# A two-layer kernel on eight cores: a last down projection in its own bank, a projection made a strand of its own, and a new order of steps

**Trace summary.** The page is one execution under the profiler, slowest core; times in us unless marked ns, Lnnn a source line. Parts: engine busy times, 40 slices in busy tenths (PEclk is TensorE's granted clock), DMA queues, the critical chain, the costliest instruction groups (busy, mean ns, idle before and its releaser), DMA issues. The chain is left out here.

```text
span 198.5 us, 3881 instructions; the slowest of 8 cores (196.3 to 198.5 us)
## 1 busy us (share of the span) xinstructions
PE 185.4 (93%) x1379; PEld 127.5 (64%) x1379; DVE 132.0 (66%) x390; ACT 115.8 (58%) x234; POOL 57.3 (29%) x86
## 2 busy tenths in 40 slices
PE   6999999999999999899999999999989987999860
PEld 2442534644443665497787889999854877899760
DVE  3467857778889998649555436867566886376245
ACT  0368616878998666893989996232211266264510
POOL 0507101677489263430220100030011062300510
PEclk9999999999999999999999999999999999999997
DMA  7899563404134123013000000000000003200111
GB/s 116 268 352 332 183 177 97 125 1 130 13 119 125 20 109 94 35 15 116 0 0 5 0 0 0 3 2 0 0 0 3 0 26 101 61 28 30 39 26 53
DMA packets 7138, 13.94 MB, mean 70 GB/s; under 512 B 872, under 2 KB 5328, under 8 KB 6864
## 3 DMA queue, kind: packets, MB, share of 16 engines
q1 hardware_dynamic: 6864, 13.17, 22.7%
q0 software_dynamic: 256, 0.52, 0.9%
HBM read 11.88 MB, written 1.82 MB: 69 GB/s over the span
## 5 line engine op out<-in xcount | busy, mean ns | idle before, releaser
L1127 DVE TENSOR_REDUCE mx<-ps 128x1 f32<-128x512 f32 x64 | 40.2, 681 | 5.5 <-PE ps L477 5.2
L901 ACT ACTIVATE pr<-ps 128x512 f32<-128x512 f32 x64 | 34.2, 615 | 5.6 <-PE ps L497 5.2
L689 PE MATMUL ps<-h,tab_b 128*128 128x256 f32 x128 | 32.3, 384 | 0.0
L689 PEld LDWEIGHTS ps<-h,tab_b 128*128 128x128 f32 x128 | 22.4, 190 | 3.1 <-issue 1.1
L1302 DVE TENSOR_TENSOR keys<-tab_w,ps 128x512 f32<-128x512 f32 x16 | 11.0, 686 | 15.9 <-ACT tab_w L1001 14.8
L571 PE MATMUL ps<-still 128*128 128x512 bf16 x68 | 18.9, 411 | 1.8 <-DVE still L1151 1.8
L1001 ACT ACTIVATE tab_w<-ps 128x512 f32<-128x512 f32 x16 | 9.4, 596 | 14.9 <-PE ps L689 14.8
L724 PEld LDWEIGHTS ps<-tab_b,keys 128*128 128x128 f32 x128 | 16.4, 191 | 1.9 <-issue 1.2
L724 PE MATMUL ps<-tab_b,keys 128*128 128x128 f32 x128 | 17.0, 276 | 0.0
L511 PE MATMUL ps<-pr,vext 128*9 128x256 f32 x256 | 16.6, 380 | 0.0
L477 PE MATMUL ps<-keys,qx 64*128 64x512 bf16 x64 | 15.4, 381 | 0.0
(11 more groups left out here) (275 smaller groups left out, 358.2 us busy)
## 6 DMA issues: line engine op xcount, KB each, us to landing
tab_c<-pack_c SPq DMA_DIRECT2D x7, 600.5 KB
tab_b<-pack_b SPq DMA_DIRECT2D x1, 3072.0 KB, 21.3
tab_a<-pack_a SPq DMA_DIRECT2D x1, 1302.5 KB, 10.3
tab_w<-pack_w SPq DMA_DIRECT2D x1, 768.0 KB, 12.4
xs_scratch<-zeros SPq DMA_DIRECT2D x1, 704.0 KB, 5.7
tab_c<-pack_c SPq DMA_DIRECT2D x1, 600.0 KB
ys_scratch<-pr SPq DMA_DIRECT2D x8, 64.0 KB, 1.5
tab_s<-pack_s SPq DMA_DIRECT2D x1, 384.5 KB, 6.2
```

The costliest lines, as they stand in the source:

```text
L689: ins = mmul(to[:, c * TH:(c + 1) * TH], chunk(w, 2 * e + c), h3[:, h * TH:(h + 1) * TH], start=True, stop=True)
L901: A(pr[:, GH * (u % 2) + i, :], bank(("score", n))[:, :], ACT.Exp, scale=float(DH) ** -0.5).then_inc(S["ex"], 1)
L1127: V.tensor_reduce(mx[:, half, h, j:j + 1], bank(("max", n))[:, :], AX.X, ALU.max).then_inc(S["mx"], 1)
```

**Starting point.**

| what | value |
|---|---|
| median of 3 runs | 200.98 us (200.37 to 201.25) |
| profiled execution, its own time | 200.45 us |
| its span, slowest core | 198.5 us (cores 196.3 to 198.5 us) |
| TensorE matmul busy | 185.4 us, 93% |
| VectorE busy | 132.0 us, 66% |
| ScalarE busy | 115.8 us, 58% |
| GpSimd busy | 57.3 us, 29% |
| granted TensorE clock, mean of the slowest core | 0.995 |

**Reference program.**

```python
x = L0_attn_x
xn = _layernorm(x, axis=-1)
s = _L0_attn_ref(xn, ...)        # Mamba-2 (4 heads of 64, state 64, 4 taps), then an MLP of 512
g = _silu(_L0_ffn_ref(xn, ...))  # softmax attention, 16 heads of 8, then top 2 of 8 experts of 256
x = x + s * g
xn = _layernorm(x, axis=-1)
s = _L1_attn_ref(xn, ...)        # linear attention: q, k to length 1, sim without softmax
g = _silu(_L1_ffn_ref(xn, ...))  # each token to its best of 8 experts of 512
x = x + s * g

# of _L0_ffn_ref: all experts on all tokens
for e in range(E):
    we = jnp.sum(jnp.where(sel == e, rw, 0.0), axis=-1)
    h = jax.nn.silu(xf @ w1[e].T) * (xf @ w3[e].T)
    out = out + h @ w2[e].T * we[:, None]

# of _L1_ffn_ref: the assignment, and a mix of the expert's result and its input
aff = x @ centroids.T
assign = jnp.argmax(aff, axis=1)
alpha = jax.nn.sigmoid(jnp.take_along_axis(aff[order], es[:, None], axis=1))
```

**Patch.** There are four parts. The last down projection of layer 0 (unit 15) gets bank 0 in place of bank 4, with a wait for the gate's activation 15 times in place of the wait for the sum. The q, k, v projection of the first half of layer 1 leaves the strand of layer 1 and becomes a strand "q" of its own with one step, with an explicit wait for its input. In layer 1's affinity step VectorE writes the one-hot `picked` ahead of the copy of the weight. And `WEAVE` is new from its first line to its last.

```diff
+LAST = NH * E - 1
...
-WEAVE = """kkkkkkkkkakakkakkkxkxmmxmmxmmxsxmmksmmmmmsmmmmsmxxmmmssssmmmammsksskmmamammssmasamsammksaaamammaaamaamaammaaaa
-amosmaaamsaaammamaassmasmamaaasaaammaasamaammaamaomaamaoosmmmabsaamamaasmmsaasmaamamabsaaaaaaaabmmaaaaamessseb
-ebeeseoaaaaaeeaoaaaaeoaaasesoesebeseebeseesbeeeeeeseeebebsleeleeeleleeeeeleeeeeeeeflelfflfllfffllflfffffflffff
-fllflfffflfffflffffflffffffffffffffffffffffffflfff"""
+WEAVE = """kkkkkkkakkksakkkakksxsxmmmsmmxxmmmssmmmssmmxxkmmmmssskmaammxxmmmsammmaaskmmmmakkmasmaaammaamsaamamsammasmamaam
+aaaammaommmaaaaamaosmamamasmaasamaaaasssamamaammsammaamammosaaaosammmmabsmaamaaaaasabsamsaaaaaaabmmasaaaameboe
+sbeeeesoaaaaeeaaaaaaesoaaeaeseoeesbesbeseesbeeeeseebeeebseleeleeeleeeeeeeleeleeeeleelllfffqlffflfflfffffflffff
+lflflffflffffflffffflffffffffffffffffffffffffflfff"""
...
-        l += [(step, h) for step in ("silu 0", "residual")] + [("q, k, v", h - 1)][:h]
+        l += [(step, h) for step in ("silu 0", "residual")]
...
-    return {"a": a, "k": front, "o": o, "b": halves, "x": x, "m": m, "s": s, "e": e, "l": l, "f": f}
+    return {"a": a, "k": front, "o": o, "b": halves, "x": x, "m": m, "s": s, "e": e, "l": l, "q": [("q, k, v", 0)], "f": f}
...
-        down_bank = lambda u: bank(("down", u)) if u < E else PS[4]
+        down_bank = lambda u: bank(("down", u)) if u < E else PS[0 if u == LAST else 4]
...
                 if u < E:
                     bank_free(("down", u))
+                elif u == LAST:
+                    pe.wait_ge(S["sa"], LAST)
                 elif u > E:
                     pe.wait_ge(S["eacc"], JH * u)
...
             def project_1(h):
+                pe.wait_ge(S["xn1T"], h + 1)
                 for j in range(JH * h, JH * (h + 1)):
...
                 best(tiles)
-                V.tensor_copy(tw[:, 0, own], top[:, own, 0]).then_inc(S["topf"], 1)
                 V.tensor_tensor(picked[:, own, :], bc(C["iota"], JH), wide(topf[:, own, 0]), ALU.is_equal
                                 ).then_inc(S["picked"], 1)
+                V.tensor_copy(tw[:, 0, own], top[:, own, 0]).then_inc(S["topf"], 1)
```

More of the change, by code:

```diff
@@ L89 @@
     "dve_chain pool_chain").split()
-WEAVE = """kkkkkkkkkakakkakkkxkxmmxmmxmmxsxmmksmmmmmsmmmmsmxxmmmssssmmmammsksskmmamammssmasamsammksaaamammaaamaamaammaaaa
-amosmaaamsaaammamaassmasmamaaasaaammaasamaammaamaomaamaoosmmmabsaamamaasmmsaasmaamamabsaaaaaaaabmmaaaaamessseb
-ebeeseoaaaaaeeaoaaaaeoaaasesoesebeseebeseesbeeeeeeseeebebsleeleeeleleeeeeleeeeeeeeflelfflfllfffllflfffffflffff
-fllflfffflfffflffffflffffffffffffffffffffffffflfff"""
+WEAVE = """kkkkkkkakkksakkkakksxsxmmmsmmxxmmmssmmmssmmxxkmmmmssskmaammxxmmmsammmaaskmmmmakkmasmaaammaamsaamamsammasmamaam
+aaaammaommmaaaaamaosmamamasmaasamaaaasssamamaammsammaamammosaaaosammmmabsmaamaaaaasabsamsaaaaaaabmmasaaaameboe
+sbeeeesoaaaaeeaaaaaaesoaaeaeseoeesbesbeseesbeeeeseebeeebseleeleeeleeeeeeeleeleeeeleelllfffqlffflfflfffffflffff
+lflflffflffffflffflffffffffffffffffffffffffffflfff"""
 CP = -(-sum(PACK_C.values()) // GROUPS)
```

**Estimate beforehand.** TensorE was taken to set the pace, with only its idle time to win or lose. 200.98 + 1.6 - 1.0 = 201.6 us, lowered to 201.3 us for stall partly absorbed in later waits; range 199.4 to 203.3 us.

**Effect.** New time over old: 1.0091, so slower.

| what | before | changed |
|---|---|---|
| median of 20 runs | 201.00 us (200.19 to 201.63) | 202.92 us (201.39 to 204.68) |
| ratio, 95% interval | | 1.0091 (1.0071 to 1.0111) |
| span of the profiled execution, slowest core | 198.5 us | 201.5 us |
| spans of its eight cores | 196.3 to 198.5 us | 197.3 to 201.5 us |

The time lies inside the range of 199.4 to 203.3 us, near its upper end.

The account below looks back on a forecast made before the run.

Parts of the forecast that it names:

- Only idle time of TensorE can be won or lost: Whole kernel: TensorE sets the pace and its matmul work stays the same, 34 keep-clock steps included, so only its idle time counts.
- The input projection would stand until 16.6 us for the taps: Front: first input projection straight behind expansion 0 waits from about 15.0 us for GpSimd's first tap; 1.6 us lost.
- 1.3 us of the 1.6: Front: part of the 1.6 us stall may be absorbed in later waits of the old order, so 201.6 became 201.3 us.
- The junction and what follows win 1.0 us: Between the layers and after: 0.7 us won, and 0.3 us more if 1.84 us idle at 160 to 170 us shrinks.
- the 0.65 us wait in q, k, v vanishes: Junction, first half's q, k, v of layer 1: TensorE's wait of 0.65 us may vanish.
- the shorter chain is mostly filled again: Junction: down 15 comes about 0.6 us earlier, but keep steps still standing before the affinity mostly fill the gain.
- The late row maxima cost nothing: Front: row maxima begin near 21 us instead of 16.20 us; nothing charged, as VectorE has slack later.
- the rival of 203.3 us: Front: maxima 5 us later hold up score matmuls, VectorE's slack falls short, 2 us more lost; slower by over 0.5% 0.36.

Follow-up runs that it names:

- the junction's part alone: Changed kernel with the old order up to down projection 8: 200.41 us beside 201.31 and 201.42 us before; mean span 197.03 us.

**Why the prediction was right in its range and wrong in its reason.**

The main cause of the 1.9 us is TensorE's clock on the slowest core. The new order leaves TensorE with little to do at 13 to 17 us: a projection with four columns, one expansion, then a wait of 0.7 to 1.7 us for the tap table. After that some cores are granted half the clock for some microseconds, and the first input projection, 3.67 us at full clock, took 5.37 us on the slowest core, core 5 (clock 0.50 at 18 to 20 us). A kernel takes as long as its slowest core: in 19 of 20 runs the slowest core had a mean clock of 0.991 or less.

In numbers, by cores (a core execution is one core in one run): the mean span rose from 197.59 to 198.85 us, by 1.26 us. The cores with a mean clock of 0.992 or more average 197.78 us, 0.19 us more than before. The 86 of 160 below that average 199.77 us, 1.99 us above the others; 86/160 of 1.99 us is 1.07 us. So most of the net loss goes with the lower clock.

The front by itself costs more than the net. With only the order of the front new, the mean span was 199.53 us, 1.94 us above the 197.59 us before: 1.04 us on the cores that kept their clock, and 0.90 us more that goes with the 31 of 68 that did not. The traces give the same at one point, the start of the last gate projection of layer 0: 140.6 us before, 141.6 us with the new front on eleven cores that kept the clock there, and 143.6 us on nine that were halved. So the wait and the rest of the new order cost about 1.0 us on each core, of which the junction's gain pays back 0.6 to 0.75 us, and the halved clock costs the cores that it strikes 2 us more, which nothing pays back.

That these 2 us are the clock and not the wait is shown by two kernels that differ in the place of two keep steps. With the first input projection moved behind the third row maximum, TensorE waits elsewhere, for 0.78 us on most cores: 14 of 18 core executions were low, with a mean of 199.82 us. In its trace the one core that kept its clock, after a wait of 0.78 us, began the last gate projection at 141.1 us, and the three halved ones at 144.1 us. With two of the twenty keep steps moved into that wait 0 of 40 were low, the mean was 197.38 us, and the last gate projection began at 141.2 us. For the changed kernel itself it is not shown how many of the 86 low means come from the front: of the two in its trace one does, and the other (199.1 us) comes from the end of the kernel, behind a wait of 1.95 us. With only the front's order new, all eight low means traced come from the front.

Point by point:

- *Only idle time of TensorE can be won or lost, as the matmul work stays the same.* This is the step that failed. The work stayed the same and its speed did not: TensorE was busy for 187.9 us on the slowest core beside 185.4 us before. The prediction had the stretch that does it in view and took its price to be the idle time alone.
- *The input projection would stand until 16.6 us for the taps, 1.6 us lost.* The wait came and ended at 16.55 us on core 1, after 1.71 us of idle time; on the others it was 0.72 to 1.57 us. For cores at full clock the price was somewhat high: with the order of the front alone new they were 1.04 us slower (198.63 beside 197.59 us), where the forecast kept 1.3 us of the 1.6. As the price of the stretch it was too low: over all cores it cost 1.94 us (199.53 beside 197.59 us), and the program took 203.24 beside 200.90 us.
- *The junction and what follows win 1.0 us, since the 0.65 us wait in q, k, v vanishes and the shorter chain is mostly filled again.* The size was too high by 0.3 to 0.4 us, and the reason was off. The wait of 0.65 us stayed. The chain, forecast to be filled again, kept 0.74 us as far as the ranks of layer 1 (153.31 to 152.57 us, from the same start of the last gate projection). TensorE's idle time at 160 to 170 us went from 1.84 to 1.60 us (core 1). With the junction's part alone the mean span fell by 0.56 us (197.59 to 197.03 us).
- *The late row maxima cost nothing, since VectorE has slack.* They did start late, at 21.3 us (core 1) and 23.4 us (core 5). Whether that costs anything is not shown, as no run moved them alone. With the two keep steps moved, the first three maxima begin at 17.4 us and the fourth at 25.0 us, behind two input projections. That kernel has neither the wait nor a low clock, and it was still 0.56 us slower than the same junction with the old front (197.38 beside 196.82 us, on one chip). The late maxima may be a part of that; it was not looked into.
- *201.3 us, 0.3 us above the time before.* The cores at full clock came out 0.19 us above theirs. The range held 202.92 us because it was wide enough for the rival of 203.3 us; but that rival named VectorE, and the loss of its size came mainly from the clock. That the measured time fell inside the range is luck as far as the reason goes.

On the clock the Trainium skill, page "TensorE: Matmul & The Clock Gate", section "What's actually happening", says that the clock is gated at one of two rates by how busy the engine has lately been, and that what the gate looks at does not start with the kernel, so the same matmuls can fall on either side. The traces agree: in one execution of the changed kernel core 1 stood for 1.71 us and ran on at 1.00, and core 5 stood for 1.12 us and ran on at 0.50.

Left open: how much of the junction's gain belongs to the bank, the order or the one-hot, as no part of it was undone alone; the time of the whole program with the two keep steps moved, for which there is no figure to set beside 201 us; what the new front costs beside the wait and the clock; what lengthens the wait at the end of the kernel on some cores (1.95 us on one of the changed kernel, at most 1.42 us in the trace before); and why filling the wait for the taps with three added keep steps left the cores at full clock 0.5 us behind the changed kernel's (198.29 beside 197.78 us), of which the fill's own time on late cores is one likely part.

**What to carry to other kernels.**

Keep steps (matmuls on zeros that nobody reads) at the front do two things: they stand where a wait would be, and they hold the clock. When an order is rearranged, look at each stretch that becomes sparse, not just at the sum of idle time: the price of a short wait can be a following stretch of matmuls at half speed, here 1.7 to 2.8 us behind waits of 0.7 to 2.2 us. Read the span and clock of all cores and over many runs, and look up in a trace where a low mean clock comes from: a drop that takes about half of the cores by chance sets nearly every run of an eight-core kernel.

**What the runs showed of the hardware that was not expected.**

- A wait of 0.78 us, with a four-column projection and an expansion around it, was enough for the clock to fall to 0.50 on two of the three cores traced with it. The length of the wait doesn't tell the risk. With only the front's order new, the clock fell in or behind waits of 0.72 to 1.21 us and 2.23 us on eight cores, and stayed at 1.00 on four with waits of 0.72, 0.72, 1.63 and 1.84 us.
- The clock came back while the projection ran: 0.71 at 20 to 22 us and 1.00 behind it on core 5 of the changed kernel. Its cost was 1.7 us for one projection of 3.67 us (5.37 us), 2.3 us for two in a row (9.40 beside 7.14 us), and 2.8 us for one behind a wait of 2.23 us (6.44 us).
- The clock can fall again at the end. On core 2 of the changed kernel, behind a wait of 1.95 us at 189 to 191 us, it was 0.66 at 192 to 194 us, and the last eight matmuls took 1.60 us and not 1.06 us.
